# Result loads of a token pair as one transfer, the last one on ScalarE's queue, and another PSUM bank for one step's products

### What does this kernel compute?

```python
def _L0_ffn_ref(x, gate_w, w1, w3, w2):          # x: 4096 tokens x 128
    gate_logits = xf @ gate_w.T                    # 8 experts
    weights, indices = jax.lax.top_k(gate_logits, 2)
    weights = jax.nn.softmax(weights, axis=-1)
    combine = jnp.zeros((N, E), dtype=xf.dtype).at[jnp.arange(N)[:, None], indices].add(weights)
    out = jnp.zeros_like(xf)
    for e in range(E):
        h = jax.nn.silu(xf @ w1[e].T) * (xf @ w3[e].T)   # hidden size 384
        y = h @ w2[e].T
        out = out + combine[:, e:e + 1] * y
    return out.reshape(B, T, D)
...
t = t + _L0_ffn_ref(_ln_t(t), L0_ffn_gate_w, L0_ffn_w1, L0_ffn_w3, L0_ffn_w2)
```

### What does the change do?

Each pair's two buffers of results now lie side by side, so that one transfer of 512 KB reads both halves of a pair (one count of 16 on its semaphore where two were needed). The transfer of pair 7 is issued by ScalarE, after its own waits for all scatters, while SyncE issues that of pair 6. The second-layer products of step 34, the last but one, go to the second bank of `p_h1` and no longer to `p_y`; from step 36 of the loop on TensorE waits for the copy one step further back.

```diff
--- before.py
+++ after.py
@@ -348,9 +348,10 @@
         cc = area(star_area, 0)
         ci = area(images[:, :], 0)
         cr = [area(t[:], 0) for t in (rw2, turned_b)]
-        y_homes = [(ci(512), ci(512)) for _ in range(4)] + [(take(512), take(512)) for take in cr]
-        y_homes += [(cc(512), cc(512)) for _ in range(PAIRS - EARLY)]
-        ya, yb = ([home[k] for home in y_homes] for k in range(2))
+        y_homes = [ci(1024) for _ in range(4)] + [take(1024) for take in cr] + [cc(1024) for _ in range(PAIRS - EARLY)]
+        y_both = [home.rearrange("p (k n) -> p k n", k=2) for home in y_homes]
+        ya, yb = ([home[:, k, :] for home in y_both] for k in range(2))
+        y_pairs = y_dram[0:2 * NTOK, :].rearrange("(k i p q) d -> i p k (q d)", k=2, p=P, q=4)
 
         psum = ctx.enter_context(nc.psum_tensor("psum", [P, 8, 512], F32))
         bank = [psum[:, n, :] for n in range(8)]
@@ -398,6 +399,10 @@
 
             at = (ps_rank if batch < 2 else p_rank)[:, 0:n * E]
             return at.rearrange("p (t e) -> p t e", e=E)
+
+        def y_bank(q):
+
+            return p_h1[1] if q == STEPS - 2 else p_y
 
         def x_turned(q):
             return "f_pe", q + 1
@@ -561,11 +566,8 @@
                 row = sp.snap(row_reg, min_val=0, max_val=ROWS - P)
                 sp.dma_start(xg_all[:, j % BUFS, :], xs_dram[ds(row, P), :]).then_inc(S[f"g_x{j % BUFS}"], 16)
 
-            y_pairs = y_dram[0:2 * NTOK, :].rearrange("(k i p q) d -> k i p (q d)", k=2, p=P, q=4)
-
             def load_results(i):
-                for k, y in enumerate((ya[i], yb[i])):
-                    sp.dma_start(y, y_pairs[k, i]).then_inc(S[f"c_in{i}"], 16)
+                sp.dma_start(y_both[i], y_pairs[i]).then_inc(S[f"c_in{i}"], 16)
 
             def first_of_round(r):
                 sp.wait_ge(S["q_tables"], r + 1)
@@ -602,8 +604,7 @@
             for i in range(EARLY - 1):
                 send(i)
             results_out(STEPS)
-            for i in range(EARLY, PAIRS):
-                load_results(i)
+            load_results(EARLY)
             for i in range(EARLY - 1, PAIRS):
                 send(i)
             sp.wait_ge(S["out_sent"], 16 * PAIRS)
@@ -906,7 +907,7 @@
                                       scale=mix[:, k, 4 * i + t:4 * i + t + 1])
 
             def weigh_results(i):
-                act.wait_ge(S[f"c_in{i}"], 32)
+                act.wait_ge(S[f"c_in{i}"], 16)
                 act.wait_ge(S["q_mixed"], 1)
                 weigh(yb, 1, i, 0).then_inc(S["c_weighed_b"], 1)
                 for t in range(4):
@@ -932,6 +933,9 @@
                     act.activation(q_exp, q_diff, ACT.Exp).then_inc(S["q_exp_done"], 1)
                 if JOIN_STEP <= p < JOIN_STEP + EARLY:
                     weigh_results(p - JOIN_STEP)
+            for b in range(Y_BUFS // 2):
+                act.wait_ge(S[f"y_out{b}"], 16 * sum(len(tiles(q)) for q in range(b, STEPS, Y_BUFS // 2)))
+            act.dma_start(y_both[PAIRS - 1], y_pairs[PAIRS - 1]).then_inc(S[f"c_in{PAIRS - 1}"], 16)
             for i in range(EARLY, PAIRS):
                 weigh_results(i)
 
@@ -1187,7 +1191,7 @@
                 for n, j in enumerate(tiles(q)):
                     cols = ds(expert.pop(j) * DIM, DIM)
                     for c in range(HC):
-                        mm = pe.matmul(p_y[:, n * P:(n + 1) * P], hidt[q % 2][:, n * HID + c * P:n * HID + (c + 1) * P],
+                        mm = pe.matmul(y_bank(q)[:, n * P:(n + 1) * P], hidt[q % 2][:, n * HID + c * P:n * HID + (c + 1) * P],
                                        w2s[:, c, cols], start=(c == 0), stop=(c == HC - 1))
                 return mm
 
@@ -1232,7 +1236,7 @@
                     pe.wait_ge(S["w2_in"], 16)
                 if p >= 2:
                     wait_step(pe, hidden_copied, p - 2)
-                    wait_step(pe, y_copied, p - 3)
+                    wait_step(pe, y_copied, p - 3 if p < STEPS else p - 4)
                     if 2 <= p < 6:
                         late_gating(p - 2)
                     if p == 3:
@@ -1674,7 +1678,7 @@
                 wait_step(dve, y_made, q)
                 wait_done(dve, S[f"y_out{q % (Y_BUFS // 2)}"], 32 * (q // (Y_BUFS // 2)))
                 n, b = len(tiles(q)) * P, 2 * q % Y_BUFS * P
-                return dve.tensor_copy(yo[:, b:b + n], p_y[:, 0:n])
+                return dve.tensor_copy(yo[:, b:b + n], y_bank(q)[:, 0:n])
             def mixtures():
                 dve.wait_ge(S["q_exp_done"], 1)
                 then(dve.tensor_scalar(q_den, q_exp, 1.0, None, ALU.add))
@@ -1683,7 +1687,7 @@
                 dve.wait_ge(S["q_mixed"], 1)
 
             def second_expert(i):
-                dve.wait_ge(S[f"c_in{i}"], 32)
+                dve.wait_ge(S[f"c_in{i}"], 16)
                 for t in range(1, 4):
                     tile = T[:, 4 * i + t, :]
                     dve.scalar_tensor_tensor(out=tile, in0=yb[i][:, t * DIM:(t + 1) * DIM],
```

### Where does the old version spend its time?

One profiled execution on the slowest core, in us unless ns is written; L12 is line 12 of the kernel. 1 busy time (PEld: TensorE's weight loads), 2 busy tenths in 40 slices (PEclk: granted clock), 3 DMA queues, 4 the chain that ended last, 5 costly groups with the idle time before them and its releaser, 6 DMA issues.

```text
span 359.6 us, 7572 instructions
## 1 busy us (share of the span) xinstructions
PE 322.7 (90%) x2191; PEld 270.5 (75%) x2191; DVE 240.4 (67%) x812; ACT 172.7 (48%) x359; POOL 219.7 (61%) x255
## 2 busy tenths in 40 slices
PE   1799999999989999999599999999999999998920
PEld 0566666535368888878398899999999999998920
DVE  3488777868667678998447778696455455446744
ACT  2356666554324444333256445456544555546823
POOL 4465544302596976887786474277777777773550
PEclk9999999999999999999979999999999999999985
DMA  7993645584333265919274041223342233229435
GB/s 222 334 240 98 208 165 171 172 298 99 86 95 72 47 130 176 310 52 372 77 242 113 25 115 50 69 83 97 98 111 83 83 87 88 86 67 322 176 104 204
DMA packets 33404, 51.52 MB, mean 143 GB/s; under 512 B 6372, under 2 KB 18296, under 8 KB 32712
## 3 DMA queue, kind: packets, MB, share of 16 engines
q1 hardware_dynamic: 27736, 41.75, 39.1%
q0 software_dynamic: 4320, 8.92, 7.5%
q10 hardware_dynamic: 1312, 0.40, 0.7%
HBM read 28.45 MB, written 19.42 MB: 133 GB/s over the span
## 4 chain that ended last, share of the span: by engine, by line
PE 64%; DVE 17%; DMA 7%; issue 4%; POOL 4%; ACT 2%; SPq 1%; ACTq 1%; POOLq 0%; DVEq 0%
PE psum L1206 16%; PE psum L1190 10%; PE psum L1012 7%; PE psum L1085 5%; PE psum L1183 5%; PE psum L1055 3%; PE psum L1097 3%; PE psum L983 3%; PE psum L959 2%; PE psum L968 2%; PE psum L1175 2%; POOL y_dram L734 2%; DMA xs_dram<-images,idx_dispatch 2%; PE psum L1076 1%; DMA shared<-xs_dram 1%
## 5 line engine op out<-in xcount | busy, mean ns | idle before, releaser
L734 POOL DMA_INDIRECT y_dram<-spec,idx_scatter x71 | 68.8, 970 | 28.8 <-issue 18.3
L704 POOL DMA_INDIRECT xs_dram<-images,idx_dispatch x64 | 62.3, 974 | 32.3 <-issue 17.7
L1206 PE MATMUL psum<-RS,xgt_hl 128*128 x142 | 52.0, 366 | 4.5 <-DVE shared L1671 3.1
L1671 DVE TENSOR_TENSOR shared<-shared,psum 128x384 f32<-128x384 f32 x71 | 38.1, 552 | 21.2 <-ACT shared L895 20.8
L895 ACT ACTIVATE shared<-psum 128x384 f32<-128x384 f32 x71 | 34.3, 488 | 37.0 <-PE psum L1206 36.8
L1206 PE MATMUL psum<-w_hi,xgt_hl 128*128 x142 | 48.8, 344 | 0.0
L1206 PE MATMUL psum<-w_lo,xgt_hl 128*128 x142 | 37.7, 347 | 0.0
L1677 DVE COPY spec<-psum 128x256 f32<-128x256 f32 (+1 forms) x36 | 15.1, 419 | 31.4 <-PE psum L1175 27.1
L631 POOL TENSOR_TENSOR buf<-star 128x512 f32<-128x512 f32 (+1 forms) x8 | 10.2, 1272 | 40.1 <-DVE star L1271 40.1
L1012 PE MATMUL psum<-xp_s,sp 128*64 128x256 f32 x288 | 33.1, 383 | 0.0
L1206 PEld LDWEIGHTS psum<-RS,xgt_hl 128*128 128x128 f32 x142 | 27.4, 193 | 5.6 <-issue 5.6
(11 more groups left out here) (202 smaller groups left out, 702.1 us busy)
## 6 DMA issues: line engine op xcount, KB each, us to landing
shared<-xs_dram SPq DMA_DIRECT2D x71, 65.0 KB, 2.0
w_dram<-shared SPq DMA_DIRECT2D x18, 256.0 KB, 2.1
turned_b<-in_w SPq DMA_DIRECT2D x12, 256.0 KB, 3.7
w_lo<-w_dram SPq DMA_DIRECT2D x2, 1536.0 KB, 8.8
turned_b<-spec SPq DMA_DIRECT2D x8, 256.0 KB, 4.1
rw<-spec SPq DMA_DIRECT2D x8, 256.0 KB, 3.8
images<-y_dram SPq DMA_DIRECT2D x8, 256.0 KB, 4.6
out<-T SPq DMA_DIRECT2D x8, 256.0 KB, 2.0
```

What stands on the lines that cost most here:

```text
L704: pool.indirect_dma_start(xs_dram, bass.IndirectOffsetOnAxis(ap=idx_dispatch[:, b, k, t:t + 1], axis=0), XR[:, 2 * b + t // 4, t % 4, :], ...
L734: pool.indirect_dma_start(y_dram, bass.IndirectOffsetOnAxis(ap=idx_scatter[:, j:j + 1], axis=0), yo[:, b * P:b * P + P], None).then_inc(S[ ...
L1206: mm = pe.matmul(h[:, 0:HID], xgt[j // 2 % 2][xs][:, j % 2 * P:j % 2 * P + P], w_hl[ws][:, cols], start=(n == 0), stop=(n == 2))
L1671: dve.tensor_tensor(hid[j // 2 % 2][j % 2], silu[j % 2], p_h3[j % 2][:, 0:HID], ALU.mult).then_inc(S["f_hid"], 1)
```

### How fast was the old version?

| | |
|---|---|
| time, median of 3 runs | 364.11 us (362.25 to 364.9) |
| the profiled execution's own time | 361.32 us |
| its span | 359.6 us |
| TensorE busy (matmul) | 322.7 us, 90% |
| VectorE, GpSimd, ScalarE busy | 240.4, 219.7, 172.7 us |
| granted TensorE clock, mean | 0.975 of full speed |
| TensorE's share of the chain that ended last | 64% |

### What was predicted before the run?

At the end GpSimd's scatters, the last reads, VectorE's sums and the stores were taken to set the time. Terms of -0.3 (step 31), 0 (bank) and +0.4 us (last reads) gave +0.1 us: 364.1 us, range 362.5 to 365.4.

### What happened to the run time?

Run time went up by 0.54%.

With 20 runs of each, the changed kernel takes 364.83 us (363.66 to 366.61) and the kernel before 362.82 us (361.71 to 364.9). The ratio is 1.0054, 95% interval 1.004 to 1.0069: slower by about 2.0 us (0.0054 x 362.8), between 1.5 and 2.5 us.

What follows compares the result with a forecast made beforehand.

Steps and rivals of the forecast that it cites:

- the prediction's sum: Whole kernel: -0.3 us at step 31, 0 for the bank, +0.4 us at the last reads, together +0.1 us.
- The mechanism at the end: Last reads: pair 7, asked for at the same moment, delays pair 6 by up to 1.4 us; counted as +0.4 us net.
- the saved issue: Last reads: one issue for pair 6 saves up to 0.4 us of four issues' 1.75 us.
- both reductions: Last reads: up to 1.4 us counted as +0.8 for packets already mixed in before, then 0.4 us off for issue.
- The reads ahead of step 31: Step 31: one issue for pair 0 starts its second half up to 0.48 us sooner; -0.3 us, between 0 and -0.6.
- The bank: Last scatters: TensorE's 0.38 us wait for VectorE's copy goes, but the last scatter stays where it is: 0.
- VectorE needs pair 7 only 1.6 us after pair 6, so its earlier landing buys nothing: VectorE's sums at the end: pair 7 lands earlier but is needed only 1.6 us after pair 6, so no gain.
- The other side: Slower by over 1%: later pairs crowd out pair 0, pair 7 crowds out pair 6, 2 us each, 368.1 us; chance 0.04.

### Why was the prediction wrong: pair 6 shares the engines with pair 7?

**What moved the time.** The kernel became 2.0 us slower (ratio 1.0054, 1.004 to 1.0069), where the prediction's sum had +0.1 us. The measured 364.83 us does lie inside the range that was given, 362.5 to 365.4 us, but by luck: the range was laid around 364.11 us, the median of 3 runs of the kernel before, and the median of 20 is 362.82 us. The main cause of the change is the read of pair 7 on ScalarE's queue. It starts together with the read of pair 6, and VectorE and ScalarE can do nothing at the end until pair 6 is whole. From the last issues to VectorE's first sum it took 3.43 us before and 5.06 us after. With pair 7 moved back behind pair 6 on SyncE's queue it took 3.70 us (ratio 1.0017, 0.9994 to 1.004). With pair 7 on ScalarE's queue and every pair in two transfers, as before, it took 4.90 us (1.0034, 1.0009 to 1.006). The queue alone is worth 1.4 to 1.5 us. One transfer a pair adds 0.2 to 0.3 us to that wait, and the other bank 0.34 us ahead of it.

**How.** These are the first microseconds after the last issues (stretch, length, busy time of TensorE, its weight loads, VectorE, ScalarE and GpSimd, TensorE's clock, DMA share, GB/s). The kernel before:

```profile
350.74:351.74 1.00, 0.00 (x0) 0.00 (x0) 0.00 (x0) 0.00 (x0) 0.00 (x0) 0.50 0.55 213
351.74:352.74 1.00, 0.00 (x0) 0.00 (x0) 0.00 (x0) 0.00 (x0) 0.00 (x0) 0.50 0.98 367
352.74:353.74 1.00, 0.00 (x0) 0.00 (x0) 0.57 (x3) 0.57 (x2) 0.00 (x0) 0.50 1.05 401
```

The changed kernel:

```profile
352.69:353.69 1.00, 0.00 (x0) 0.00 (x0) 0.00 (x0) 0.00 (x0) 0.00 (x0) 0.50 1.13 133
353.69:354.69 1.00, 0.00 (x0) 0.00 (x0) 0.00 (x0) 0.00 (x0) 0.00 (x0) 0.50 0.74 240
354.69:355.69 1.00, 0.00 (x0) 0.00 (x0) 0.00 (x0) 0.00 (x0) 0.00 (x0) 0.50 1.03 395
```

Before, VectorE is at work in the third of these stretches: 0.57 us busy by 353.74, 4.0 us after the first issue. After, it is idle through all three, though 768 KB have gone by: those were bytes of both pairs. The trace's packets say it directly. Each transfer ends in 16 packets of 4 bytes that tell of its completion. The last of those of pair 6 started 3.03 us after the issue before and 4.63 us after. By then 39 of pair 7's 256 packets of 2 KB had started before, and 225 after. The 186 more are 0.95 us at 400 GB/s (an estimate from these counts and the rate in the last row of each view). The rest of the 1.60 us is a slower start, 133 and 240 GB/s where 213 and 367 stood. Cutting pair 7's transfer from 512 to 128 KB took the wait from 5.06 us to 4.13 us in short pieces and to 4.20 us in whole ones, so what pair 6 pays for is, in the main, pair 7's bytes.

The Trainium skill, "DMA: Bandwidth & Descriptors", section "Issuing engines are not separate DMA queues", says that DMAs started by different engines run on the same 16 DMA engines and interleave, so that issuing on several engines saves only issue time. The trace agrees: issue fell from 1.75 us for four transfers (0.89 us for two on one queue) to 0.45 us, the packets of both reads ran interleaved, and pair 6 came 1.63 us later.

**Point by point.**

- *The mechanism at the end was named, its size was not.* The prediction said that pair 7, asked for at the same moment, delays pair 6 by up to 1.4 us. Then it cut that to 0.8 us, since a neighbour's packets had already been mixed in before, and took off 0.4 us for the saved issue, to reach +0.4 us. This is the step that failed, in both reductions. The full 1.36 to 1.47 us came from the queue; of pair 7's packets only 39 of 256 had been mixed in before, some 0.2 us at 400 GB/s. The saved issue brought nothing: on one queue, one transfer for pair 6 took 3.70 us where two took 3.43 us. This step holds 1.2 of the 1.9 us by which the sum fell short.
- *The reads ahead of step 31 had the wrong sign.* It was to gain 0.3 us from one issue a pair. In the traces the saved issue did not bring pair 0 forward: TensorE's idle time there was 1.10 us on average with two transfers a pair (three kernels, 0.90 to 1.47) and 1.71 us with one (five kernels, 1.27 to 2.02). With that change alone, beside the new bank, the ratio was 1.0 (0.998 to 1.002), so the sign rests on the traces and not on the times, and the ranges overlap.
- *The bank was taken as 0 and cost 0.34 us.* It was right that the scatters follow each other without waiting for the copy, and so gain nothing: TensorE's wait of 0.38 us vanished, and the last scatter did not come sooner. It was missed that the earlier copy moves VectorE's work that follows it forward against the scatters. VectorE's last add and last copy of the expert part now start 0.23 and 0.44 us into the third of the last five scatters, where they started 0.61 and 0.82 us into it. That scatter took 1.34 or 1.35 us in all seven kernels with the new bank, where it took 1.00 us, and all later ones start later by it. The time of the kernel with the bank alone (ratio 0.9992, 0.9965 to 1.002) neither shows this nor speaks against it. What lengthens that scatter was not tried and stays open.
- *VectorE needs pair 7 only 1.6 us after pair 6, so its earlier landing buys nothing:* the 1.6 us was right, the earlier landing was not. The second sums began at 354.77 us before and at 358.34 us after, each 1.6 us behind the first. But pair 7 landed 5.6 us after the issues with the change and 4.8 us after the first issue before, so on its own queue it came later too. Nor is its landing always free of cost on one queue: in one profiled kernel with the four reads of before it landed 5.5 us after the first issue, and VectorE waited 0.47 us for it.
- *The other side was named in part with the right mechanism:* pair 7 crowding out pair 6 and later pairs crowding out pair 0, 2 us each and 368.1 us in all. The first came to 1.4 to 1.5 us. At pair 0 some tenths were lost, and that they come from crowding by later pairs is not shown.

The sum after the fact: +0.22 us from step 31 on, +0.34 us for the scatters, +1.63 us for the last reads, 2.2 us by the two traces against 2.0 us by the times. The first term lies within the spread at its place.

### What carries over to other kernels?

Where a consumer takes two reads in order and the DMA engines are the limit, ask for them in that order on one queue: here a second queue made the first read wait for most of the second one's bytes. In the sum, charge the first read with the bytes that are started beside it (here 384 KB for 0.9 us), and credit a saved issue only where the DMA engines are idle for want of it. When a change removes a wait on an engine that leads to nothing, still look at what its successors now run into.

### What did the runs show of the hardware?

One transfer of 512 KB started more slowly than two of 256 KB from the same queue. The second microsecond after the issue moved 113 GB/s, where the kernel before moved 213 GB/s (203 and 205 GB/s in the two other kernels that end with its four reads), and pair 6 was 0.27 us later; then both reached 397 to 401 GB/s. Size is not the only thing that slows the start: with transfers of 256 KB on two queues that microsecond moved 102 GB/s. This is the kernel with one transfer a pair on one queue, in the same view:

```profile
351.47:352.47 1.00, 0.00 (x0) 0.00 (x0) 0.00 (x0) 0.00 (x0) 0.00 (x0) 0.50 0.60 113
352.47:353.47 1.00, 0.00 (x0) 0.00 (x0) 0.00 (x0) 0.00 (x0) 0.00 (x0) 0.50 0.98 358
353.47:354.47 1.00, 0.00 (x0) 0.00 (x0) 0.30 (x2) 0.30 (x1) 0.00 (x0) 0.50 1.03 397
```

The Trainium skill, "DMA: Bandwidth & Descriptors", section "Rules for kernel authors", advises 128 partitions and at least 1 MiB in one DMA for the most bandwidth. Going from 256 to 512 KB a transfer raised no rate here (397 against 401 GB/s), and the first bytes came no sooner; no transfer of these kernels' results reaches 1 MiB, so the advice itself is not tested. Why the larger one starts more slowly was not isolated.

Two reads issued together did not start together. In the changed kernel ScalarE's read was issued 0.01 us after SyncE's; SyncE's first packet started 1.06 us after the first issue and ScalarE's 2.21 us after it. With two transfers a pair the two were 1.03 and 1.97 us. Why is open.
